# Edge chunks loaded in pairs: 16384 B rows and one signal per batch in a graph-network kernel

**Trace summary.** One profiled execution on the slowest core, in us unless ns is written; L12 is line 12 of the kernel. 1 busy time (PEld: TensorE's weight loads), 2 busy tenths in 40 slices (PEclk: granted clock), 3 DMA queues, 4 the chain that ended last, 5 costly groups with the idle time before them and its releaser, 6 DMA issues.

```text
span 613.2 us, 11235 instructions
## 1 busy us (share of the span) xinstructions
PE 585.9 (96%) x3335; PEld 343.3 (56%) x3335; DVE 375.6 (61%) x1044; ACT 349.9 (57%) x498; POOL 227.6 (37%) x291
## 2 busy tenths in 40 slices
PE   5789999989999999999999999999999998999998
PEld 2455555645655555454668543433343434888886
DVE  6845545435667656646466898988888886322222
ACT  5245656623121221322225799989999975777773
POOL 4345565600000000000034566776666663695000
PEclk7699999999999999999999999999999999999999
DMA  8999999999999999999212467646556553011112
GB/s 325 402 414 402 420 417 419 399 401 371 383 355 368 392 366 375 372 383 352 78 46 55 70 115 112 113 93 120 110 110 115 111 113 68 27 77 77 77 77 84
DMA packets 101853, 140.47 MB, mean 229 GB/s; under 512 B 82763, under 2 KB 83745, under 8 KB 89141
## 3 DMA queue, kind: packets, MB, share of 16 engines
q1 hardware_dynamic: 101669, 139.72, 67.7%
q10 hardware_dynamic: 144, 0.26, 0.2%
HBM read 114.29 MB, written 6.40 MB: 197 GB/s over the span
## 4 chain that ended last, share of the span: by engine, by line
PE 77%; DMA 15%; DVE 2%; issue 1%; SPq 1%; ACT 1%; POOL 1%; ACTq 0%; DVEq 0%; POOLq 0%
DMA ring_mem<-edges_in 14%; PE ps L1636 14%; PE ps L1294 13%; PE ps L1540 12%; PE ps L1549 11%; PE ps L1414 7%; PE ps L1329 7%; PE ps L1335 7%; PE ps L1324 2%; PE ps L1406 1%; SPq L429 1%; DMA big<-side 1%; ACT ring_mem L790 1%; DVE ring_mem L1170 0%; DVE ring_mem L1172 0%
## 5 line engine op out<-in xcount | busy, mean ns | idle before, releaser
L1041 DVE TENSOR_TENSOR big<-big,ps 128x64 f32 x319 | 70.7, 222 | 96.8 <-PE ps L1324 49.7
L1294 PE MATMUL ps<-ring_mem,side 128*32 128x256 f32 (+1 forms) x1596 | 102.5, 395 | 15.6 <-DMA ring_mem<-edges_in 15.6
L1540 PE MATMUL ps<-side,ring_mem 128*128 128x512 f32 x196 | 93.7, 600 | 2.4 <-ACT ring_mem L790 2.4
L1294 PEld LDWEIGHTS ps<-ring_mem,side 128*32 128x32 f32 (+1 forms) x1596 | 51.1, 112 | 51.0 <-issue 26.2
L1636 PE MATMUL ps<-side,ring_mem 128*128 128x256 f32 x360 | 77.9, 379 | 0.0
L1636 PEld LDWEIGHTS ps<-side,ring_mem 128*128 128x128 f32 x360 | 68.4, 190 | 9.3
L735 ACT ACTIVATE side<-ps 128x512 f32<-128x512 f32 (+1 forms) x50 | 25.5, 511 | 81.2 <-PE ps L1294 81.2
L674 POOL TENSOR_TENSOR ring_mem<-ring_mem 128x512 f32<-128x512 f32 x48 | 61.2, 1275 | 28.8 <-DVE ring_mem L1184 28.8
L872 ACT ACTIVATE ring_mem<-big 128x1024 uint16 (+1 forms) x45 | 60.6, 1356 | 15.7 <-PE ps L1636 15.7
L635 POOL MEMSET ring_mem<- 128x128 f32 x1 | 0.2, 205 | 176.7 <-PE ps L1294 176.7
L1540 PEld LDWEIGHTS ps<-side,ring_mem 128*128 128x128 f32 x196 | 34.1, 189 | 53.3 <-issue 27.2
(11 more groups left out here) (144 smaller groups left out, 832.2 us busy)
## 6 DMA issues: line engine op xcount, KB each, us to landing
ring_mem<-edges_in SPq DMA_DIRECT2D x99, 1024.0 KB, 7.9
x_sb<-x_in SPq DMA_DIRECT2D x16, 384.0 KB, 5.7
result<-x_sb SPq DMA_DIRECT2D x16, 384.0 KB
ring_mem<-ring_mem SPq DMA_TRANSPOSE x49, 2.4
big<-side SPq DMA_TRANSPOSE x49, 3.1
side<-later_w_in SPq DMA_DIRECT2D x1, 512.0 KB, 7.6
ring_mem<-edges_in SPq DMA_DIRECT2D x2, 256.0 KB, 5.0
ring_mem<-L_ffn_W_x_in SPq DMA_DIRECT2D x2, 256.0 KB, 3.0
```

The costliest lines, as they stand in the source:

```text
L1041: dve.tensor_tensor(win, win, found[:, :, q * WINDOW:(q + 1) * WINDOW], ALU.add).then_inc(groups_added, 1)
L1294: return mm(ps[q * WINDOW:(q + 1) * WINDOW, SUM_BANKS[h], col:col + F], lhsT=hot[0:parts, h * 2 + j, t, :], rhs=ring8[0:parts, h * 2 + j, ...
L1540: last = mm(ps[:, s % 2, :], lhsT=xn_t[:, s % 2, k, :], rhs=wc[:, k, :], start=(k == 0), stop=(k == KF - 1))
```

**Timings so far.**

| | before |
|---|---|
| time, median of 3 runs | 614.66 us (613.57 to 614.98) |
| the profiled execution's own time | 614.99 us |
| its span | 613.2 us |
| PE busy | 585.9 us, 96% of the span |
| DVE / ACT / POOL busy | 375.6 / 349.9 / 227.6 us |
| edge loads of 1 MB | 99 issues, 7.9 us median from issue to landing |
| share of the chain that ended last: PE | 77% |
| share of that chain: edge loads | 14% |

**Task.**

```python
def _L0_gnn_ref(vertex_features, edge_features, edge_index, W1, b1, W2, b2, W3, b3):
    receivers_idx = edge_index[1]
    aggr = jax.ops.segment_sum(edge_features, receivers_idx, num_segments=num_vertex)
    collected = jnp.concatenate([vertex_features, aggr], axis=-1)
    h = jax.nn.relu(collected @ W1 + b1)
    h = jax.nn.relu(h @ W2 + b2)
    return h @ W3 + b3
...
x = x + _L0_gnn_ref(_layernorm(x, axis=-1), edge_attr_256, edge_index, ...)
x = x + _L0_ffn_ref(_layernorm(x, axis=-1)[None], ...)[0]   # attention over 64 slices, 8 heads
```

**Change tried.** The first 84 chunks lie in memory as 42 pairs. For each partition the 8 KB of the first chunk and the 8 KB of the second stand side by side, so that one transfer of 2 MB fills a half of the ring with rows of 16384 B. It has one semaphore, and TensorE waits once per batch. A pair is issued when the sums of both chunks that its slots held are done. The transfers of the rest of `dst` are issued behind the first pair; they stood between the first and the second chunk. The 16 chunks of 112 partitions at the end keep one transfer and one semaphore each. The loops behind `sp.If(far > 0)` reread the edges for indices that need it, and read half of each long row.

```diff
+            def rows_of_pair(b):
+                return edges[bass.ds(b * (2 * CHUNK_EDGES), 2 * CHUNK_EDGES), :].rearrange("(p n) f -> p (n f)", p=P)
+
+            def load_pair(b, h):
+                sp.dma_start(ring8[:, 2 * h:2 * h + 2].rearrange("p s t f -> p (s t f)"), rows_of_pair(b)
+                             ).then_inc(edge_in[2 * h], 16)
...
             def batch(b, h, i, groups, parts, what):
-                for j in range(2):
+                if parts == P:
+                    if past(b, 2):
+                        sp.wait_ge(win_psum, b * 2 - 2)
+                    load_pair(b, h)
+                    if isinstance(b, int) and b == 0:
+                        rest_of_dst()
+                for j in range(0 if parts == P else 2):
                     c, s = b * 2 + j, h * 2 + j
-                    if past(c, UNROLL):
-                        sp.wait_ge(win_psum, c - (UNROLL - 1))
+                    sp.wait_ge(win_psum, c - (UNROLL - 1))
                     if before(c, FULL_CHUNKS):
                         load_chunk(c, s, groups, parts, edge_in[s])
                     else:
                         tail_chunk(s, edge_in[s])
-                    if isinstance(c, int) and c == 0:
-                        rest_of_dst()
...
                 pe.wait_ge(edge_in[h * 2], loaded)
                 if groups == 2:
-                    pe.wait_ge(edge_in[h * 2 + 1], i * 16 + 16)
...
-                    if j == 1:
-                        pe.wait_ge(edge_in[h * 2 + 1], loaded + (16 * (TAIL_GROUPS - 1) if tail else 0))
+                    if j == 1 and parts == LAST_P:
+                        pe.wait_ge(edge_in[h * 2 + 1], loaded - FOURS // UNROLL * 16 + (16 * (TAIL_GROUPS - 1) if tail else 0))
...
+    def pair_rows(rows):
+        f = rows.shape[1]
+        return rows.reshape(-1, 2, P, SUBTILES, f).transpose(0, 2, 1, 3, 4).reshape(-1, f)
...
-        'edges': np.concatenate([chunk_rows(edges[:two], 2, P), chunk_rows(edges[two:four], CHUNK_GROUPS, P),
+        'edges': np.concatenate([pair_rows(chunk_rows(edges[:two], 2, P)),
+                                 pair_rows(chunk_rows(edges[two:four], CHUNK_GROUPS, P)),
                                  chunk_rows(edges[four:last], CHUNK_GROUPS, LAST_P), edges[last:]]),
```

More of the change, by code:

```diff
@@ L501, in _, with reload @@
             far = sp.value_load(far_i[0:1, 0:1], min_val=0, max_val=1)
-            def reload(c, groups, parts):
+            def reload(c, groups, parts, b=None, j=None):
                 sp.wait_ge(gen_group, c + 1)
-                load_chunk(c, 0, groups, parts, gen_e_in)
+                if parts == P:
+                    half_row = SUBTILES * F
+                    sp.dma_start(ring8[:, 0].rearrange("p t f -> p (t f)"),
+                                 rows_of_pair(b)[:, j * half_row:(j + 1) * half_row]).then_inc(gen_e_in, 16)
+                else:
+                    load_chunk(c, 0, groups, parts, gen_e_in)
                 if parts == P:
@@ L529, in _ @@
                                  ).then_inc(gen_x_in, 16)
[L530 to L533, removed]
+                with sp.Fori(0, TWOS // 2) as b:
+                    for j in range(2):
+                        reload(b * 2 + j, 2, P, b, j)
+                with sp.Fori(TWOS // 2, FOURS // 2) as b:
+                    for j in range(2):
+                        reload(b * 2 + j, CHUNK_GROUPS, P, b, j)
                 with sp.Fori(FOURS, FULL_CHUNKS) as c:
```

**Estimate beforehand.** Transfers were taken to set the pace until about 112 us, TensorE afterwards. The terms summed as 614.66 - 1.6 + 0.9 = about 613.9 us, 8 times in 10 between 610.3 and 618.2.

**Outcome.** The edit cost 1.1% of the run time.

| | before | after |
|---|---|---|
| median | 614.12 us (613.51 to 614.98, 4 runs) | 620.63 us (620.35 to 622.06, 4 runs) |
| ratio | | 1.0111, 95% interval 1.0086 to 1.0136 |
| span of the profiled execution | 613.2 us | 618.5 us |

The changed kernel is 6.5 us slower. First, lines of its page: the span, TensorE's busy time, the chain that ended last by engine, and the issues of the pairs (count, size, median from issue to landing).

A forecast was written before the change was run, and what follows sets the result against it.

The forecast's parts named there:

- the margin in that stretch: TensorE-paced stretch: loads land 7.8 us after issue, 9.9 at most, against 8.4 to 10.0 us available; no loss counted.
- The gain from long rows: Edge loads: 16384 B rows estimated to save 0.08 us per batch, 1.6 us over 20 batches.
- Batch 20: Lost overlap: with one signal the first chunk's sums start only after the second lands, about 0.9 us lost.
- the two small terms: Long rows' gain of 1.6 us over 20 batches, and batch 20's lost overlap of about 0.9 us.
- the strongest way to a slower kernel: 150 to 270 us: landing margin fails, long rows bring nothing; 0.9 + 3.5 us more, about 619 us; slower had 0.30.

**Why the prediction was wrong.**

The prediction said 613.9 us (its terms give 613.96), within 610.3 to 618.2; the kernel took 620.63.

**Main cause.** The loss comes from joining the loads of chunks 40 to 83, in the stretch where TensorE sets the pace. A half of the ring is refilled only when both its chunks are summed, by one transfer of 2 MB that has to land whole before the first sum. It landed 9.0 us after issue in the median and 10.7 us at most, and TensorE could spare 8.4 to 10.0 us. So TensorE waited for edges six times behind 142 us, 5.2 us in all, where the profiled execution before had no such wait; the spans differ by 5.3 us. A second profiled execution of the changed kernel had three such waits, 2.4 us, and a span 3.3 us longer than before. With pairs only for the first 40 chunks the kernel took 614.73 us, no different from before, and no such wait was left. With the edges laid out as in the changed kernel, but each chunk loaded and awaited singly, it took 614.53 us, also no different.

**The failed step** was the margin in that stretch, between a load's landing and the start of its sums, which the prediction put at nothing: "That just holds, so I count nothing there." The runs showed 5.2 us and 2.4 us of waits there. Its own figures did not bear that out: loads landed up to 9.9 us after issue, and the time that it reckoned to have ran from 8.4 to 10.0 us. These landing times, 7.8 us in the median, were also those of single loads of 1 MB, and of a joined pair what counts is its last byte. The kernel before already showed it: the second load of one pair landed 9.9 us after issue, 0.2 us ahead of its own sums, and 0.8 us behind the start of the batch. With only TensorE's wait made joint, for both chunks before the first sum, and loads as before, the kernel took 615.79 us (+0.36%, interval 0.13 to 0.59%).

**The split of the loss.** With the issue and the wait of a pair both made joint, but two loads of 8192 B rows, the kernel took 617.39 us (+0.48%, 0.31 to 0.65%). With one 2 MB transfer of 8192 B rows it took 620.49 us (+1.02%, 0.80 to 1.24%), as much as the changed kernel measured beside it (618.75 us, +0.87%, 0.59 to 1.14%). So by the times about half is the joint issue and wait, and half the single transfer; the length of the rows is no part that can be measured. The intervals of the two kernels with short rows lie apart, that of the changed kernel just overlaps the lower one. With the issue alone joint no loss is shown (+0.06%, -0.15 to 0.28%).

**The gain from long rows** was taken as 0.08 us per batch, 1.6 us in 20 batches. From batch 5 to 16, eleven batches in which the transfers set the pace, the period was (109.38 - 44.34) / 11 = 5.91 us, against (110.06 - 44.58) / 11 = 5.95: 0.04 us per batch, half of it. It bought nothing that could be measured: pairs for the first 40 chunks alone gave a ratio of 1.0008 (0.9989 to 1.0027). At batch 16 the changed kernel was 0.68 us ahead; that was gone at batch 19, which waited 0.90 us where it had not waited before.

**Batch 20** was to lose 0.9 us; it is the first behind the 40 chunks whose batches were awaited whole before too. It did wait, 2.06 us in one piece in place of 0.86 and 1.32 us in two, and TensorE's next piece of work began at 133.63 us, as before (133.66). So the two small terms, which were to give a gain of 0.7 us in all, gave 0.03 us to there; the large error is behind it.

**What was right:** the strongest way to a slower kernel, that this margin does not hold, was the one that came true, by its mechanism. It was priced at 0.5 us in a third of the batches, 3.5 us; the waits were 0.4 to 1.4 us in six batches of the first execution, 5.2 us. That its 619 us came near is in part luck, as it counted 0.9 us for batch 20 that were not lost. It was held too unlikely, with 0.30 for a slower kernel.

The Trainium skill, DMA: Bandwidth & Descriptors, section "Measured (HBM→SBUF, 128 partitions, SWDGE, issued from GpSimd)", advises transfers of at least 1 MiB and shows a higher rate at 16 MB than at 1 MB. Here loads of 1 MB already ran at 415 GB/s between 40 and 110 us, one transfer of 2 MB with the same rows at 413, so no higher rate came of the larger one, and it lost time. The same page of the Trainium skill, section "Why a DMA increments its semaphore by 16 and not by 1", says that only the full count means that all data has landed. With one signal the sums of the earlier half have to wait for all of the transfer: in the kernel before, where the second load of one pair landed 9.9 us after issue, the first had landed 2.4 us ahead of it.

**Still open:** why one 2 MB transfer costs more than two of 1 MB issued one behind the other and awaited together. The kernel with two loads and the one with a single transfer of the same rows ran on two chips, each against the kernel before on its own, and their traces do not tell them apart: the last byte of a pair landed 8.5 us after the first issue in the median and 11.5 us at most with two loads, 8.8 and 10.4 us with one. Their profiled executions have spans of 617.2 and 617.5 us, the first of them the slowest of its kernel's ten runs. So this half rests on the repeated times. The order of the rows within a transfer was not tried apart from the count of transfers.

**What to carry to other kernels.**

Before two loads are merged, compare the landing of the last byte with the start of the first use, and not the median of single loads with the mean slack; where a buffer is refilled just in time, the finer signal is the prefetch. Where the merged loads were issued and awaited together anyway, as for the first 40 chunks here, the merge cost nothing that could be measured, and gained nothing either. A margin that lies within the spread of the landings (8.4 to 10.0 us against 8.5 to 10.7 us here) is to be counted as waits.

**What the runs showed that was not expected.**

In the kernel that issued and awaited both loads of a pair together, but as two transfers, one wait of 2.52 us was followed by slower TensorE work. The sums of that batch took 3.55 us against 1.93, and the next batch began 176.30 - 168.76 = 7.54 us later, against 5.94 us between batches with the longer of two pieces of other work (5.15 us with the shorter). From 168.7 to 172 us the granted clock was 0.50, the 1.2 GHz level, against 1.00 (2.4 GHz) ahead of the wait; the window from 168 to 176 us has a mean of 0.79 (the column behind those of the engines):

```profile
168.00:176.00 8.00, 7.24 (x43) 3.37 (x44) 2.41 (x9) 0.60 (x1) 0.00 (x0) 0.79 0.57 211
```

With the 7.54 - 5.94 = 1.6 us behind it, that wait came to about 4.1 us in this execution. Near its start, where the transfers set the pace, the changed kernel has a like place: it waited 2.46 us before the sums that began at 31.39 us, and these took 3.35 us at a granted clock of 0.50 to 0.61. There the clock had been at 0.60 ahead of the wait too, from 26.0 to 28.9 us. Its waits behind 112 us, up to 2.06 us, left the sums at 1.93 us.
